# The residual and the gate move into the second expert stage, and the combining stage goes

**Profiler page.** How to read it: one execution, slowest core, us unless ns; L and a number is a source line. 1 busy time by engine, 2 the same in 40 slices (tenths; PEclk the granted TensorE clock), 3 DMA queues, 4 the chain that set the end, 5 groups by cost and what they waited for, 6 DMA issues and landing times. The chain is left out here.

```text
span 1256.9 us, 25292 instructions
## 1 busy us (share of the span) xinstructions
PE 1001.6 (80%) x6549; PEld 597.6 (48%) x6550; DVE 886.6 (71%) x2171; ACT 555.0 (44%) x913; POOL 426.2 (34%) x682
## 2 busy tenths in 40 slices
PE   4519999928886799998999979999988534999970
PEld 2217777726754234343344434444334313877760
DVE  5776666638897588886788758887852876666644
ACT  3414444315544356653566536664664211434430
POOL 2744565533333022221122112221221463555540
PEclk8659999968998799999999989999999765999995
DMA  8712111233875954442144444440000751121117
GB/s 276 227 37 89 62 64 63 63 114 110 290 233 179 152 80 69 69 69 44 27 69 70 67 70 65 70 70 4 19 18 1 227 175 55 64 64 63 63 55 267
DMA packets 91208, 121.67 MB, mean 97 GB/s; under 512 B 11088, under 2 KB 61296, under 8 KB 90864
## 3 DMA queue, kind: packets, MB, share of 16 engines
q1 hardware_dynamic: 78640, 95.85, 32.3%
q0 software_dynamic: 7488, 20.46, 5.3%
q10 hardware_dynamic: 4992, 4.22, 1.0%
HBM read 76.32 MB, written 43.78 MB: 96 GB/s over the span
## 5 line engine op out<-in xcount | busy, mean ns | idle before, releaser
L853 DVE TENSOR_REDUCE top_scores<-side 128x1 f32<-128x128 f32 x720 | 360.2, 551 | 91.7 <-PE side L847 64.7
L1379 ACT ACTIVATE p_v<-s_ps 128x1024 f32<-128x1024 f32 (+3 forms) x384 | 301.4, 813 | 233.1 <-PE s_ps L1548 230.8
L1362 POOL TENSOR_SCALAR_AFFINE_SELECT p_v<-p_v 128x256 f32<-128x256 f32 x256 | 104.0, 407 | 457.0 <-ACT p_v L1379 456.7
L843 PE MATMUL side<-k,q 96*128 96x128 bf16 x720 | 219.6, 334 | 27.6 <-DMA k<-k_parts 8.8
L1548 PE MATMUL s_ps<-q,k 99*128 99x512 bf16 (+3 forms) x768 | 191.3, 332 | 12.4 <-issue 5.6
L1533 PE MATMUL sum_ps<-p_v,v 128*32 128x512 f32 (+3 forms) x1536 | 165.3, 502 | 1.6 <-POOL p_v L1362 1.3
L843 PEld LDWEIGHTS side<-k,q 96*128 96x128 bf16 x720 | 68.4, 97 | 200.5 <-DVE top_scores L853 141.5
L644 ACT CAST h_high<-h_cols 128x256 fp32r<-128x256 f32 x156 | 63.4, 407 | 154.1 <-DVE h_cols L696 146.2
L696 DVE TENSOR_SCALAR h_cols<-h_cols_ps,b_t 128x128 f32<-128x128 f32 x312 | 88.0, 344 | 60.7 <-PE h_cols_ps L761 60.7
L847 PE MATMUL side<-mask,ident_bf 128*128 128x128 bf16 x480 | 105.2, 222 | 0.0
L597 POOL DMA_INDIRECT x_rows<-xn_tok,x_token x78 | 78.2, 1003 | 65.2 <-POOL x_token L588 55.0
(11 more groups left out here) (190 smaller groups left out, 1672.0 us busy)
## 6 DMA issues: line engine op xcount, KB each, us to landing
raw<-in_L_ffn_W_dram SPq DMA_DIRECT2D x64, 256.0 KB, 3.5
q<-q_parts SPq DMA_DIRECT2D x96, 128.0 KB, 4.6
k<-k_parts SPq DMA_DIRECT2D x96, 128.0 KB, 7.0
xn_tok<-xn SPq DMA_DIRECT2D x16, 512.0 KB, 3.7
v_rows<-p_v SPq DMA_DIRECT2D x16, 512.0 KB, 8.2
v<-v_rows SPq DMA_DIRECT2D x16, 512.0 KB, 8.7
q_parts<-p_parts SPq DMA_DIRECT2D x8, 768.0 KB, 3.6
k_parts<-p_parts SPq DMA_DIRECT2D x8, 768.0 KB, 4.3
```

The lines of the kernel that those rows point to most:

```text
L843: last = nc.tensor.matmul(bank[:, 0:keys], q[0:LANES, hd, i * P:(i + 1) * P], kk[0:LANES, hd, h * HALF:h * HALF + keys], start=True, stop= ...
L853: return nc.vector.reduce_max(k.top[:, h, hd, i:i + 1], bank[:, 0:keys_sought(i, h)], AX_X)
L1362: nc.gpsimd.affine_select(out=probs[t % 2][:, p, :, 0:P], in_=probs[t % 2][:, p, :, 0:P], compare_op=ALU.is_ge, fill=0.0, base=0, pattern= ...
L1379: nc.scalar.activation(probs[t % 2][:, p, :, 0:n], s_ps[p][:, :, 0:n], ACT.Exp).then_inc(probs_made[p], 1)
```

**Old kernel.**

- time, median of 3 runs: 1257.16 us (1256.84 to 1258.49)
- span of the profiled execution: 1256.9 us
- PE busy: 1001.6 us (80%)
- DVE busy: 886.6 us (71%)
- ACT busy: 555.0 us (44%)
- POOL busy: 426.2 us (34%)
- 990 to 1010 us (second routing): DVE busy, DMA share, moved: 17.95 us, 0.81, 273 GB/s
- 1030 to 1050 us (second routing, sorting): DVE busy, PE clock granted: 19.17 us, 0.50
- 1110 to 1150 us (second expert stage): PE, DVE, ACT, POOL busy, DMA share: 38.36, 25.55, 17.07, 23.34 us, 0.21
- 1240 to 1257 us (combining): DVE busy, DMA share: 9.59 us, 1.00

**Task.**

```python
x = x + 0.5 * ffn(layernorm(x))        # top-1 mixture of 8 experts
x = x + attn(layernorm(x))             # 16 heads, causal
x = x + 0.5 * ffn(layernorm(x))        # the same weights again; the change acts here

def ffn(x):                            # 4 x 1024 tokens of 256
    logits = tokens @ Wr + br
    probs = softmax(logits)
    expert = argmax(probs)
    max_prob = probs[expert]
    h = relu(tokens @ W1[expert] + b1[expert])     # 256 -> 512
    y = h @ W2[expert] + b2[expert]                # 512 -> 256
    return y * max_prob
```

**Patch.** Only the second mixture and what follows it change. `route` stores x itself beside the normalized rows, in a DRAM tensor whose rows are 2 KB (normalized row, then row of x), splits the gate into three bf16 parts, marks them with the one-hot of the slots in the buffer of the normalized rows, and gets the gate of every slot row by a second one-hot product per block. `experts` gathers the 2 KB rows; VectorE adds the bias into `y_part` and, in a second operation, computes y_part * gate + row of x; GpSimd scatters the finished rows to the output and drops those whose index is out of bounds. A gather waits for the finished rows of the slot whose buffer it takes. `combine_out` is gone.

```diff
@@ -156,6 +156,8 @@
         slot_row = sb("slot_row", [P, BLOCKS], I32)
         slot_block = sb("slot_block", [P, BLOCKS], I32)
         unused = sb("unused", [P, SLOT_BLOCKS])
+        gate_left = sb("gate_left", [P, BLOCKS])
+        gate_part = [sb(f"gate_part{n}", [P, BLOCKS], BF16) for n in range(3)]
         slot_f = sb("slot_f", [P, SLOT_BLOCKS])
         if first:
             b1_rows = sb("b1_rows", [E * KH, P])
@@ -169,12 +171,14 @@
         MARKS = 3
         at_block = sb("at_block", [P, BLOCKS, MARKS, SLOT_BLOCKS], BF16)
         past = sb("past", [P, SLOT_BLOCKS, E])
+        at_gate = xn[:].rearrange("p j d -> p (j d)").bitcast(BF16)[:, 0:BLOCKS * MARKS * SLOT_BLOCKS].rearrange(
+            "p (i m s) -> p i m s", m=MARKS, s=SLOT_BLOCKS)
 
         turned = [ps(f"turned{u}", [P, 2, KD, P]) for u in range(2)]
         logits_ps = ps("logits_ps", [HALVES * R_PAD, HALF])
         tokens_ps = ps("tokens_ps", [P, HB, HALVES * R_PAD])
         count_ps = ps("count_ps", [P, 2, E, BLOCKS])
-        slots_ps = ps("slots_ps", [P, MARKS, SLOT_BLOCKS])
+        slots_ps = ps("slots_ps", [P, 2 * MARKS, SLOT_BLOCKS])
         b1_ps = ps("b1_ps", [P, E * KH])
 
         small_in = sem("small_in")
@@ -183,6 +187,7 @@
         spread_made = sem("spread_made")
         xn_made = sem("xn_made")
         xn_out = sem("xn_out")
+        x_stored = sem("x_stored")
         turned_made = sem("turned_made")
         turned_used = sem("turned_used")
         logits_made = sem("logits_made")
@@ -222,11 +227,13 @@
             def store(b):
                 for h in range(HALVES):
                     sp.wait_ge(xn_made, b * SEQ_BLOCKS + (h + 1) * HB)
-                    sp.dma_start(k.xn_rows[bass.ds(b * SEQ_BLOCKS + h * HB, HB), :, :].rearrange("i p d -> p i d"),
+                    rows = k.xn_rows if first else k.both_rows[:, :, 0:D]
+                    sp.dma_start(rows[bass.ds(b * SEQ_BLOCKS + h * HB, HB), :, :].rearrange("i p d -> p i d"),
                                  xn[:, h * HB:(h + 1) * HB, :]).then_inc(xn_out, 16)
 
             if not first:
                 load_weights(0)
+                sp.dma_start(k.both_rows[:, :, D:2 * D].rearrange("i p d -> p i d"), k.x[:]).then_inc(x_stored, 16)
             store(0)
             if first:
                 load_weights(0)
@@ -234,6 +241,8 @@
                 store(b)
                 load_weights(b)
             sp.wait_ge(xn_out, 16 * B * HALVES)
+            if not first:
+                sp.wait_ge(x_stored, 16)
 
         @block.scalar
         def _(act):
@@ -366,6 +375,11 @@
             ordered(nc.vector.reduce_sum(total[:], weight[:], AX_X))
             ordered(nc.vector.reciprocal(k.gate[:], total[:]))
             ordered(nc.vector.tensor_scalar(k.gate[:], k.gate[:], 0.5, None, ALU.mult))
+            if not first:
+                ordered(nc.vector.tensor_copy(gate_part[0][:], k.gate[:]))
+                ordered(nc.vector.tensor_tensor(gate_left[:], k.gate[:], gate_part[0][:], ALU.subtract))
+                ordered(nc.vector.tensor_copy(gate_part[1][:], gate_left[:]))
+                ordered(nc.vector.tensor_tensor(gate_part[2][:], gate_left[:], gate_part[1][:], ALU.subtract))
 
             dve.wait_ge(counted, 1)
             ordered(nc.vector.tensor_tensor_scan(
@@ -410,6 +424,12 @@
             nc.vector.tensor_tensor(at_block[:, :, 1, :], at_block[:, :, 0, :],
                                     k.block_index[:].unsqueeze(2).broadcast_to([P, BLOCKS, SLOT_BLOCKS]),
                                     ALU.mult).then_inc(at_made, 1)
+            if not first:
+                dve.wait_ge(xn_out, 16 * B * HALVES)
+                for n in range(3):
+                    nc.vector.tensor_tensor(at_gate[:, :, n, :], at_block[:, :, 0, :],
+                                            gate_part[n][:].unsqueeze(2).broadcast_to([P, BLOCKS, SLOT_BLOCKS]),
+                                            ALU.mult)
             dve.wait_ge(slot_block_made, 1)
             for b in range(B):
                 some = slice(b * SEQ_BLOCKS, (b + 1) * SEQ_BLOCKS)
@@ -434,6 +454,10 @@
             ordered(nc.vector.scalar_tensor_tensor(unused[:], slots_ps[:, 0, :], 1.0,
                                                    k.unused_row[:], ALU.subtract, ALU.mult))
             ordered(nc.vector.tensor_tensor(k.slot_out[:], unused[:], slot_f[:], ALU.add))
+            if not first:
+                ordered(nc.vector.tensor_copy(k.slot_gate[:], slots_ps[:, 3, :]))
+                for n in (4, 5):
+                    ordered(nc.vector.tensor_tensor(k.slot_gate[:], k.slot_gate[:], slots_ps[:, n, :], ALU.add))
 
         @block.gpsimd
         def _(pool):
@@ -511,8 +535,11 @@
             for j in range(BLOCKS):
                 if j % SEQ_BLOCKS == 0:
                     pe.wait_ge(at_made, j // SEQ_BLOCKS + 2)
-                last = nc.tensor.matmul(slots_ps[:], at_row[:, j, :], at_block[:, j, :, :],
-                                        start=(j == 0), stop=(j == BLOCKS - 1))
+                last = nc.tensor.matmul(slots_ps[:, 0:MARKS, :], at_row[:, j, :], at_block[:, j, :, :],
+                                        start=(j == 0), stop=(j == BLOCKS - 1), skip_group_check=not first)
+                if not first:
+                    last = nc.tensor.matmul(slots_ps[:, MARKS:, :], at_row[:, j, :], at_gate[:, j, :, :],
+                                            start=False, stop=(j == BLOCKS - 1), skip_group_check=True)
             last.then_inc(slots_made, 1)
 
 
@@ -520,6 +547,7 @@
     with ExitStack() as ctx:
         k.w1_rest = ctx.enter_context(nc.sbuf_tensor(f"w1_rest_{layer}", [P, E * KD, HID], F32R))
         k.w2_rest = ctx.enter_context(nc.sbuf_tensor(f"w2_rest_{layer}", [P, E * KH, D], F32R))
+        k.slot_gate = ctx.enter_context(nc.sbuf_tensor(f"slot_gate_{layer}", [P, SLOT_BLOCKS], F32))
         route(nc, k, layer)
         experts(nc, k, layer)
 
@@ -537,7 +565,9 @@
             return nc.alloc_semaphore(f"{name}_{layer}")
 
         AHEAD = 4
-        x_rows = [sb(f"x_rows{u}", [P, D]) for u in range(AHEAD)]
+        last_stage = layer == 1
+        x_rows = [sb(f"x_rows{u}", [P, 2 * D if last_stage else D]) for u in range(AHEAD)]
+        y_part = sb("y_part", [P, D])
 
         x_high = [sb(f"x_high{u}", [P, KD, P], F32R) for u in range(2)]
         x_rest = [sb(f"x_rest{u}", [P, KD, P], F32R) for u in range(2)]
@@ -570,6 +600,7 @@
         h_split = sem("h_split")
         y_made = sem("y_made")
         y_copied = sem("y_copied")
+        y_biased = sem("y_biased")
         y_out = [sem(f"y_out{u}") for u in range(2)]
         PAIRS = SLOT_BLOCKS // 2
         STEP = 2 * AHEAD
@@ -591,20 +622,26 @@
 
             def fetch(j, u, n, fresh=False):
                 if not fresh:
-                    pool.wait_ge(x_turned, j - (AHEAD - 1))
+                    pool.wait_ge(y_copied if last_stage else x_turned, j - (AHEAD - 1))
                     pool.sem_inc(k.passed, 1)
                 copy_token(x_token[u], k.slot_token, j, n)
                 nc.gpsimd.indirect_dma_start(
-                    out=x_rows[u][:], out_offset=None, in_=k.xn_tok,
+                    out=x_rows[u][:], out_offset=None, in_=k.both_tok if last_stage else k.xn_tok,
                     in_offset=bass.IndirectOffsetOnAxis(ap=x_token[u][:], axis=0)).then_inc(x_in[u], 16)
 
             def send(j, u, n):
                 pool.wait_ge(y_copied, j + 1)
                 pool.sem_inc(k.passed, 1)
                 copy_token(y_token[u], k.slot_out, j, n)
-                nc.gpsimd.indirect_dma_start(
-                    out=k.y_tok, out_offset=bass.IndirectOffsetOnAxis(ap=y_token[u][:], axis=0),
-                    in_=y_rows[u][:], in_offset=None).then_inc(y_out[u], 16)
+                if last_stage:
+                    nc.gpsimd.indirect_dma_start(
+                        out=k.out_tok, out_offset=bass.IndirectOffsetOnAxis(ap=y_token[u][:], axis=0),
+                        in_=y_rows[u][:], in_offset=None, bounds_check=N_TOK - 1,
+                        oob_is_err=False).then_inc(y_out[u], 16)
+                else:
+                    nc.gpsimd.indirect_dma_start(
+                        out=k.y_tok, out_offset=bass.IndirectOffsetOnAxis(ap=y_token[u][:], axis=0),
+                        in_=y_rows[u][:], in_offset=None).then_inc(y_out[u], 16)
 
             for j in range(AHEAD):
                 fetch(j, j, j + 1, fresh=True)
@@ -682,9 +719,22 @@
                 else:
                     dve.wait_ge(y_out[u], 16 * pair)
                 dve.wait_ge(y_made, j + 1)
-                nc.vector.tensor_tensor(y_rows[u][:], y_ps[u][:],
-                                        b2[:, bass.ds(e, 1), :].rearrange("p a d -> p (a d)"),
-                                        ALU.add).then_inc(y_copied, 1)
+                bias = b2[:, bass.ds(e, 1), :].rearrange("p a d -> p (a d)")
+                if not last_stage:
```

(57 more changed lines are left out.)

**Predicted.** The prediction took a balance of GpSimd and TensorE to bound the second expert stage. It summed 1257 - 31 (combining) + 18 (routing) + 22 (expert stage) = 1266 us, range 1248 to 1282, with a 0.78 chance of slower.

**After the run.** Change in run time: +1.3%.

The changed kernel takes 1272.4 us (1272.2 to 1274.4) against 1257.0 us: a ratio of 1.0134, 95% interval 1.0118 to 1.0151, so slower by 15 us. The profiled execution took 1270.9 us, 14.0 us more than the one before.

A forecast was written before the change was run, and what follows sets the result against it.

The forecast's parts named there:

- The claim that GpSimd and TensorE set the old pace: Second expert stage before the change: GpSimd and TensorE in balance bound it, an index copy starting every 4.06 us.
- The expert stage's term: Second expert stage: the gather's wait for finished rows raises 4.06 to 4.6-4.7 us a block, about 22 us over 36.
- The ring: Second expert stage: loop from gather to finished rows to next gather, 9.25 us over two blocks.
- The combining stage's term: End of the kernel: removing the combining stage takes about 31 us off, after one more VectorE operation.
- The routing's term of 18 us: Second routing: 11 us on the path from the store of x, plus 7 us of products and small operations.
- The sorting's part of 7 us: Routing: three products of 1.46 us, seven small operations and the doubled last products add 7 us.
- The strongest way to the other side: Expert stage: loop closes sooner, GpSimd keeps 4.06 us, total 1244 us; chance of a faster kernel 0.16.

**Why the prediction of a slower kernel was right, and which of its terms were off.**

The main cause of the measured 15 us is the ring that the gather's new wait closes in the second expert stage. The gather of slot j+4 waits until the finished rows of slot j free its buffer, and TensorE does the second products of slot j only after it has transposed slot j+2, so those rows need the gather of slot j+2. One turn of the ring is landing, transpose, products, bias, h_rest (VectorE's subtraction of rounded from unrounded hidden values), gate and residual, and the copy of the next gather's indices. In the chain of waits the gathers follow each other at 9.5 us for two slots. The stage's mean slot period, from the sixth index copy to the last, is 4.87 us against 4.13 before, and over these 33 periods that is 24.6 us of the 29.1 us that the stage grew. With eight buffers and the early wait, all else of the change kept, the period fell to 4.31 us and the kernel took 1252.5 us, 20 us less than the changed kernel and 0.26% less than the one before. Of the kernels measured it is the only one in which the removal of the combining stage paid.

The claim that GpSimd and TensorE set the old pace, at 4.06 us a slot, held in kind: GpSimd works through the steady stretch of the old stage without waiting for another engine. What share TensorE has in it, no run isolates. The period was read from one pair of rows; between 1140 and 1178 us the index copies follow each other in 4.06 to 4.21 us, 4.12 in the mean.

The claim that the length of the ring costs, and not the wait as such, held. With the later wait alone in the kernel before, the period stayed 4.12 us in the steady stretch and the kernel took 1259.4 us against 1256.6; with the gather narrowed to 1 KB rows in the changed kernel the landing fell from 3.4 to 2.8 us, the mean period to 4.58 us and the time to 1264.6 us. Apart from the row that it adds in the end and the place of its normalized rows in DRAM that kernel does the same work, so the doubled bytes are worth 8 us through the ring. By the Trainium skill ("DMA: Bandwidth & Descriptors", Anatomy of one DMA — SWDGE (gpsimd) path), a transfer that GpSimd issues takes about 2.0 us plus its bytes at 436 GB/s; an estimate from that is 0.3 us more for 256 instead of 128 KB. This trace has 0.6 us, and the measurement decides.

The expert stage's term was too small: 22 us forecast, 29.1 us measured. The forecast's own figures, half of 9.25 us less 4.06 over 36 slots, give 20 and not 22. The ring was put at 9.25 us and is 9.5 in the chain and 9.7 by the mean period. In the chain, copy and landing take 4.33 us where 4.2 were forecast, and the way from the transpose to the next copy 5.15 where 5.05 were; the bytes, put at 0.4 us, measured 0.6 between the medians of the landings. The start of the stage, where the gathers have no finished rows to go by, was not counted: 3.9 us up to the sixth index copy.

The combining stage's term was too large: 31 us off the end forecast, 26.3 measured. The forecast let the span end with the last landing, about 4 us after the last issue. It ends 8.9 us after it, where the old trace, too, had 9.3 us from the last issue (1221.69) to the next stage's first transfer:

```profile
1230.96 6.14 SPq L1595 DMA_DIRECT2D y_back<-y_tok  x4
```

The step missed that the end of a stage took this time both with and without a stage behind it. A scatter lands after 2.4 us (median); what fills the rest, no run isolates.

The routing's term of 18 us came out as 13.4. The store of x ahead of the first normalized rows did hold VectorE for 10.6 us, as forecast (11), though the store itself was put at 12 us and landed 16.3 us after its issue. But the delayed sequence then ran when GpSimd had finished its weights (its work there ended at 990.2 us, VectorE's began at 996.3), and its eight operations took 2.7 us, where they took 5.8 us beside GpSimd in the kernel before:

```profile
988.17 5.77 DVE L317 TENSOR_SCALAR xn<-x,moments,scale 128x256 f32 x8 [0.27 <-DVE scale L311]
```

With the store moved behind the other transfers both effects were undone, and 7.7 us of the whole time came back. The sorting's part of 7 us measured 6.6: the three products took 6.3 us instead of the 4.4 forecast, the seven small operations 1.5, and TensorE's doubled products let VectorE wait 2.0 us, against 2.1 us that the at_row operations after them took less and 1.1 us by which one subtraction at the start was shorter.

So the direction and the mechanism came out, and the time (1266 us forecast, 1272.4 measured) lies in the range. Its nearness is in part luck: two terms were too large by 5 us each on opposite sides of the sum and cancelled, which leaves the expert stage's 7 us.

The strongest way to the other side, 1244 us with GpSimd still setting 4.06 us, did not happen, and even with the ring cut the kernel takes 1252.5 us. GpSimd's own cycle is 4.34 us then: the gap ahead of the scatter, now with a bounds check, grows from 0.85 to 0.92 us, and the 128-element copy of the gather's indices from 0.24 to 0.38 us in the mean, with 0.20 us where it runs free and up to 0.50 beside VectorE's subtraction h_rest. No run takes this neighbour away, but its timing points to it:

```profile
1161.57 0.46 POOL L623 COPY x_token<-slot_token 128x1 int32 x1
1161.57 0.75 DVE L760 TENSOR_TENSOR h_rest<-h_cols,h_high 128x256 fp32r<-128x256 f32 x2
```

In that kernel every index copy of more than 0.21 us behind the sixth overlaps one of the two halves of h_rest and ends within 0.05 us after a half does, here at 1162.03 us after 1161.98 (a half takes 0.41 us). The old kernel's long copies do the same. Beside VectorE's bias addition, which takes one input from TensorE's result memory (PSUM), a copy took 0.20 us (1139.99 us). By the Trainium skill ("SBUF — State Buffer", SBUF: two separate sides), VectorE and GpSimd share a pair of ports that one of them holds for a whole instruction, and a VectorE operation with two inputs in SBUF takes it against a GpSimd operation that reads SBUF. The trace agrees: h_rest has both its inputs in on-chip memory (SBUF), the copy reads its indices there, and the long copies end with it.

**What to carry to other kernels.**

When a buffer gets a second, later reader, write down the ring that its release closes (release, issue, landing, every step up to the last reader), divide it by the slots that one turn moves, and compare that with the pace of the busiest engine; here 9.5 us over two slots against 4.1 us turned a stage's removal into a loss. More buffers with the early wait cut the ring; here they took 20 us off and lay in the memory of x, which was free. And a large store that nobody needs soon belongs behind the small ones that free a buffer: 7.7 us here. The two were not run together.

**What the runs showed of the hardware.**

- VectorE's normalization of 128x256 fp32 took 2.67 us for eight while GpSimd was idle, and 5.77 to 5.79 us while it subtracted weights; work moved in time changed its price.
- A pair of indirect transfers costs GpSimd 4.06 us of its own time: issues of 1.0 us each, the gaps of 0.82 and 0.85 us ahead of them, and two index copies of 0.20 us. The gather's issue took 1.0 us for 1 KB as for 2 KB rows.
- A GpSimd copy of 128 indices took 0.20 us alone and up to 0.50 us beside VectorE's subtraction of two on-chip tiles; the long ones ended 0.02 to 0.05 us after one of the subtraction's halves.
- From the last scatter's issue to the next stage's first transfer were 9.3 us, to the end of the program 8.9 us, of which a landing is 2.4.
- The store of x, one transfer of 4.2 MB, landed after 16.3 us, and 14.8 us when it stood last.
